# ScalarE's Silu table load moved to the last norm, and three splits around the last attention group placed elsewhere

### Which function is being tuned?

```python
# per batch entry: x, ctx 128 x 512; 32 heads of 128; FF = 1376; all float32
n = layernorm(x)
xq = rmsnorm(n) * ln_weight
q, k, v = xq @ w_q.T, ctx @ w_k.T, ctx @ w_v.T          # 512 -> 32 x 128
score = q @ k.T + position_bias                          # per head
p = softmax(where(mask, score, -inf))                    # zero where masked
x = x + (n + (p @ v) @ w_out.T)
m = layernorm(x)
gate, up = (m @ Wg.T) * ag, (m @ Wu.T) * au
out = x + ((silu(gate) * up) @ Wd.T) * ad
```

### What was edited?

Three things change. The small `Silu` activation on `warm`, ahead of which ACT loads the table of that function, moves from behind the last group's exponentials to behind the last attention step, ahead of the copies `xT_hi` of the last norm. ACT gets one more call of `fill()`, between its copy of the second half of `pt` and its copies of `at_hi` of the last group. The counts move: ACT now makes three pieces instead of four after the copy of `at_hi` of group 6, one in the new place, and two behind the last group's copies as before; DVE makes none instead of one behind the last group's probabilities, and two instead of one behind its copy of the first half of `pt`.

```diff
 HI_FILL = [0, 0, 0, 1, 3, 1, 1, 2, 0, 0, 2, 2, 0, 0, 2, 0, 2, 1, 1, 0, 2, 2, 1, 0, 1, 2, 1, 3, 0, 2, 0, 0, 4, 0, 0,
-           0, 1, 1, 2, 1, 3, 0, 0, 3, 0, 0, 3, 0, 2, 0, 2, 0, 4, 0, 2, 4, 4, 0, 4, 0, 4, 0]
-LO_FILL = [0, 0, 0, 2, 2, 2, 4, 2, 0, 4, 2, 5, 1, 2, 4, 0, 1, 3, 4, 0, 4, 3, 1, 4, 2, 2, 1, 1, 1, 2, 3, 1, 3, 2, 0,
+           0, 1, 1, 2, 1, 3, 0, 0, 3, 0, 0, 3, 0, 2, 0, 2, 0, 3, 0, 1, 2, 4, 4, 0, 4, 0, 4, 0]
+LO_FILL = [0, 0, 0, 2, 2, 2, 4, 2, 0, 4, 2, 5, 1, 2, 4, 0, 1, 3, 4, 0, 4, 3, 1, 4, 2, 2, 0, 1, 2, 2, 3, 1, 3, 2, 0,
            2, 1, 1, 3, 1]
...
                     elif what == "values":
                         if g == G - 1:
                             take_probs(g)
+                            fill()
                         take_values(g)
                         fill()
...
                     elif what == "scores":
                         exponentials(g)
-                        if g == G - 1:
-                            act.activation(warm[:, :], minus_half[:, :], ACT.Silu).then_inc(act_warm, 1)
                         fill()
...
+            act.activation(warm[:, :], minus_half[:, :], ACT.Silu).then_inc(act_warm, 1)
             for c in range(DC):
                 act.wait_ge(x_turned, c + 2)
                 act.activation(xT[0][:, c, :], NORM_BANK[c][:, 0:S], ACT.Copy).then_inc(x_hi, 1)
```

### What did one profiled run look like?

The page is one execution under the profiler, slowest core; times in us unless marked ns, Lnnn a source line. Parts: engine busy times, 40 slices in busy tenths (PEclk is TensorE's granted clock), DMA queues, the critical chain, the costliest instruction groups (busy, mean ns, idle before and its releaser), DMA issues.

```text
span 156.6 us, 2266 instructions; the slowest of 8 cores (155.2 to 156.6 us)
## 1 busy us (share of the span) xinstructions
PE 148.6 (95%) x809; PEld 126.0 (80%) x809; DVE 124.7 (80%) x154; ACT 118.1 (75%) x214; POOL 18.2 (12%) x24
## 2 busy tenths in 40 slices
PE   6499998999999999999999999999999899999993
PEld 6499587768888888888888888898888677889872
DVE  0022506996997999999789998989995999999992
ACT  3100217999899999999699989899999849949720
POOL 1005003005300040030302100022000005000000
PEclk9959999999999999999999999999999999999999
DMA  4999999999999999999999999999999999994001
GB/s 121 231 306 328 324 316 371 345 323 339 380 312 351 359 322 337 340 351 352 339 306 332 310 310 370 335 352 331 324 382 229 327 339 337 350 155 152 0 0 67
DMA packets 8041, 46.01 MB, mean 294 GB/s; under 512 B 896, under 2 KB 1152, under 8 KB 3424
## 3 DMA queue, kind: packets, MB, share of 16 engines
q1 hardware_dynamic: 8032, 45.89, 89.3%
HBM read 45.62 MB, written 0.26 MB: 293 GB/s over the span
## 4 chain that ended last, share of the span: by engine, by line
PE 61%; DVE 16%; DMA 12%; ACT 4%; SPq 3%; issue 2%; ACTq 0%
PE bank L723 47%; DMA raw<-in_wv 12%; DVE w_lo L533 10%; PE bank L904 3%; PE bank L894 3%; PE bank L926 3%; ACT w_hi L378 2%; PE bank L855 2%; SPq L305 2%; PE bank L913 2%; DVE negmax L553 1%; DVE sc L551 1%; DVE at_lo L572 1%; DVE pr L559 1%; SPq L296 1%
## 5 line engine op out<-in xcount | busy, mean ns | idle before, releaser
L533 DVE TENSOR_TENSOR w_lo<-raw,w_hi 128x1024 fp32r<-128x1024 f32 (+1 forms) x52 | 62.4, 1236 | 9.0 <-ACT w_hi L378 8.7
L378 ACT ACTIVATE w_hi<-raw 128x1024 fp32r<-128x1024 f32 (+1 forms) x52 | 51.1, 1033 | 4.0 <-DMA raw<-in_wv 2.7
L723 PE MATMUL bank<-w_hi,cT_hi 128*128 128x512 f32 x56 | 22.8, 408 | 0.0
L343 POOL TENSOR_TENSOR bias<-bias,maskadd 128x512 f32<-128x512 f32 x8 | 12.9, 1607 | 78.8 <-DMA bias<-in_bias 78.8
L723 PE MATMUL bank<-w_hi,cT_lo 128*128 128x512 f32 x56 | 21.9, 391 | 0.0
L723 PE MATMUL bank<-w_hi,xT_hi 128*128 128x512 f32 (+1 forms) x52 | 20.4, 393 | 0.0
L533 DVE TENSOR_TENSOR w_lo<-first,w_hi 128x1024 fp32r<-128x1024 f32 x16 | 19.0, 1218 | 1.4 <-ACT w_hi L378 1.2
L723 PE MATMUL bank<-w_hi,xT_lo 128*128 128x512 f32 (+1 forms) x52 | 19.3, 380 | 0.0
L378 ACT ACTIVATE w_hi<-first 128x1024 fp32r<-128x1024 f32 x16 | 16.2, 1061 | 0.0
L723 PE MATMUL bank<-w_lo,cT_hi 128*128 128x512 f32 x56 | 15.2, 390 | 0.0
L723 PE MATMUL bank<-w_hi,at_hi 128*128 128x512 f32 x36 | 14.6, 405 | 0.0
(11 more groups left out here) (96 smaller groups left out, 234.4 us busy)
## 6 DMA issues: line engine op xcount, KB each, us to landing
raw<-in_wq SPq DMA_DIRECT2D x7, 1024.0 KB, 23.1
raw<-in_wo SPq DMA_DIRECT2D x7, 1024.0 KB, 22.5
raw<-in_wv SPq DMA_DIRECT2D x6, 1024.0 KB, 19.7
raw<-in_wk SPq DMA_DIRECT2D x4, 1024.0 KB, 22.3
bias<-in_bias SPq DMA_DIRECT2D x8, 256.0 KB, 22.5
first<-in_wv SPq DMA_DIRECT2D x2, 1024.0 KB, 20.9
first<-in_wk SPq DMA_DIRECT2D x2, 1024.0 KB, 22.6
first<-in_wgu SPq DMA_DIRECT2D x2, 1024.0 KB, 18.7
```

The lines of the kernel that those rows point to most:

```text
L343: pool.tensor_tensor(bm[g % BIAS][:, :, :], bm[g % BIAS][:, :, :], maskadd[:, :, :].broadcast_to([P, HG, S]), ALU.add).then_inc(bm_ready, 1)
L378: act.activation(part_of(w_hi, item, piece), part_of(raw, item, piece), ACT.Copy, scale=scale)\
L533: dve.tensor_tensor(part_of(w_lo, item, piece), part_of(raw, item, piece), part_of(w_hi, item, piece), ALU.subtract).then_inc(lo_ready, 1)
L723: return pe.matmul(dst, stationary[part][0:rows, c, :], chunk_of(ring, item, c, cols), start=first, stop=last)
```

### What were the times without the change?

| what | value |
|---|---|
| time, median of 2 runs | 158.7 us (158.33 to 159.06) |
| profiled execution: its own time | 158.39 us |
| profiled execution: span of the slowest core | 156.6 us |
| spans of the 8 cores | 155.2 to 156.6 us |
| PE, PE weight load, DVE, ACT, GpSimd busy | 95%, 80%, 80%, 75%, 12% |
| DMA | 46.01 MB, mean 294 GB/s |
| chain that ended last, by engine | PE 61%, DVE 16%, DMA 12%, ACT 4% |
| chain from 123.40 to 127.78 us | PE alone (values and output projections) |
| chain from 128.88 to 154.03 us | PE alone |
| granted TensorE clock, 112 to 136 us | 1.00 in each of six stretches |

### What did the forecast say?

The prediction took PE, busy 95% of the span, to bound this stretch, and counted its 0.64 us wait for DVE's copy of pt as the whole gain: 158.05 us, range 157.4 to 158.8 us, no change by the 2% bound.

### Faster or slower?

Change in run time: -0.73%.

The changed kernel takes 157.6 us in the median of its runs, and the kernel before, run beside it, 158.59 us. The ratio of the two is 0.9927, with a 95% interval of 0.9908 to 0.9945: a gain of 1.16 us (0.87 to 1.46 us, each worked out as 158.59 us times one less the ratio). The interval excludes zero, and the gain is within the 2% bound. A few executions of either kernel (176 us or more) ran on one die at a lower granted clock and are left out of the ratio, which is that of the means of the others, 157.57 us over 158.73 us, and not of the two medians.

The account below looks back on a forecast made before the run.

Parts of the forecast that it names:

- PE's wait ahead of the values goes: Ahead of the last group's values PE stands still 0.64 us for DVE's late copy of pt; the change removes this wait.
- DVE copies pt 1.3 to 1.8 us sooner: DVE's copy of pt, ending at 123.30 us before, comes at about 121.5 us, ahead of PE's need at 122.76 us.
- The sum is the whole wait of 0.64 us and no more: Total gain forecast: PE's 0.64 us of idle time ahead of the last group's values, with nothing further to win.
- PE has no other idle time here that the change touches: Reason given for limiting the gain to 0.64 us: in this stretch PE, busy 95% of the span, has no other affected wait.
- DVE's copy of pt as the one gate: Ahead of the last group's values, PE's 0.64 us wait was put down to DVE's copy of pt, ending at 123.30 us.
- The extra ACT split ahead of at_hi costs nothing: ACT's added split of 1.0 us fills the 0.60 us ahead of at_hi and the time ACT wins before.
- The way to the other side: If ACT's copy of pt's second half stays at 123.20 us, at_hi and the last projection start 0.4 us later: 159.1 us.
- The load fits before xT_hi: The moved table load runs from about 126 to 127.4 us, inside ACT's 2.40 us of idle time before xT_hi.
- Nothing behind the norm takes the gain back: After the norm everything runs 0.64 us earlier in PE's order, with neither a weight nor a buffer expected to hold it back.

### Why was the prediction right in its direction and range, and short in its sum?

**The main cause.** PE reaches the last group's values before their inputs are there. The gates are two copies: DVE's of the first half of `pt`, and ACT's of `v`. In the kernel before both ended at 123.30 us on the slowest core, 0.54 us behind the end of PE's previous product, and within 0.01 us of each other on all sixteen cores of its two profiles. Both were late because of ACT: the Silu table load with its activation took 1.52 us of ACT ahead of four splits, DVE, which had two splits to make ahead of its copy of `pt`, waited 1.53 us for the first of ACT's, and the copy of `v` stood behind the fourth. The change takes the load away from there. With that alone, and all splits at their old places, the kernel took 157.85 against 159.09 us (ratio 0.9907, 0.9877 to 0.9937), and PE's time from the last transposed probabilities to the norm's keep-running products (the PE stretch) fell from 6.83 us, in some executions 7.4 us, to 5.95 us on every core, as with the whole change. Moving the splits alone gave 157.94 us (0.9919, 0.9895 to 0.9943), but left 6.1 to 6.7 us: on seven cores the copy of `v` was still late, and on all of them the moved ACT split, late as well, held back `at_hi`. The timed runs alone can't tell the two apart; the stretches can. The two parts don't add up: the load's suffices, and the splits' alone brings 0.77 us of 0.89 to 1.49 us. More work on ACT ahead of the gates was not measured. On top of the load's move the splits add slack: with the whole change `v` is ready 1.3 to 1.9 us ahead of the end of PE's previous product, with the load alone 0.4 to 1.0 us.

**PE's wait ahead of the values goes, right.** The forecast took the 0.64 us of idle time that the profile shows ahead of the last values, and no such wait is left on any of the eight cores after.

**DVE copies pt 1.3 to 1.8 us sooner, right.** The copy ended at 122.88 us on a core whose PE ran 1.27 us later, so 1.69 us sooner than the 123.30 us of before, and it now waited for PE's transposes and no longer for ACT.

**"The sum is the whole wait of 0.64 us and no more": this term was mis-sized.** The measured gain is 1.16 us (0.87 to 1.46 us), nearly twice the forecast, and the time came out inside the stated range since that was wide enough for either. Two things were missing. First, on a core like the one read, the stretch shrank by 0.89 us: 0.64 us of idle time, 0.17 us of the overlap between products that a stop loses, and 0.08 us in the values' own row (1.13 us behind a stop, 1.05 us without one). The Trainium skill, "TensorE: Matmul & The Clock Gate", in the part "What happens when you issue a matmul", step 5, says that the drain of one product overlaps the fill of the next, so that only an isolated one pays for its drain; the traces agree, with products of 0.39 us that start 0.23 us apart. Second, the wait is not the same in every execution. Call the lag of DVE the time from PE's start on the transposes of the probabilities of group 6, the last but one, to DVE's start on masking the last group's scores. In the first profile seven of eight cores had a lag of 1.9 us and a stretch of 6.83 us; the eighth, with 2.51 us, took 7.43 us. A second profile of the same kernel had all eight cores at 2.5 us and 7.4 us; there PE also waited for DVE's `at_lo` of group 6, ahead of two earlier products, so that the forecast's "PE has no other idle time here that the change touches" fails on these cores. With the change the stretch is 5.95 us at every lag. So a core gains 0.89 us in the best case of before and 1.49 us in the worst, and the measured 1.16 us lies between them. In the traces the lag follows four DVE splits that take 5.13 us or up to 5.74 us, by how they meet GpSimd's addition of the mask to the last bias, which waits for a DMA: one split beside it took 2.33 us, and 1.22 us alone. No run varies this, and how often the kernel before meets either lag in its timed runs wasn't measured.

**DVE's copy of pt as the one gate: incomplete.** The forecast followed the name in the bracket. ACT's copy of `v` ended in the same hundredth of a microsecond and was not seen. With one DVE split moved behind the copy of `pt` the copy was ready 1.7 us before ACT's `v`, and the time didn't move (1.0008, 0.9985 to 1.0030). With one ACT split moved behind `v` the copy of `pt` held PE in its place (1.0025, 0.9998 to 1.0052). The forecast came out on the right side because the table load stands ahead of both gates, which for this step is luck: it had looked at one of them.

**The extra ACT split ahead of at_hi costs nothing, right.** After it ACT still waited 0.56 us for PE. The way to the other side that the forecast gave (the copy of the second half of `pt` stays late, and the split pushes `at_hi` back) shows in small in the run that moved the splits and left the load at its old place: `at_hi` started right behind the split with no idle time, and from the values to the norm's keep-running products PE took 4.36 to 4.39 us on seven cores, where the kernel before took 4.19 to 4.21 us and the whole change 4.11 to 4.13 us.

**The load fits before xT_hi, right.** It was expected at about 126 us and came at 127.25 us on a core whose PE ran 1.27 us later, so at the same point. 0.87 us of idle time were left there, and from the norm's transposes to the last DVE piece of the chain both kernels took 25.17 us. The Trainium skill, "ScalarE: Activation LUTs", section "What ACT_TABLE_LOAD costs", gives 1283 ns for the load and about 1380 ns for a drain with it. The load agrees (1.28 us); the drain doesn't show here, where the load with its activation cost ACT 1.52 us in all, and the measurement decides.

**Nothing behind the norm takes the gain back, right.** The 25.17 us are the same in both kernels, and no core of either is outside 25.13 to 25.18 us.

### What carries over to other kernels?

Where a wait ends, look for every operand that comes ready in the same moment, and not only for the one that the profile names; here moving work off one of two equal gates gained nothing (ratios 1.0008 and 1.0025), and moving what stood ahead of both, a table load of 1.28 us, gained at once (0.9907). A one-time cost such as a table load is best put into idle time that its engine has anyway, and both its old and its new place are to be read from that engine's timeline. Price a wait by the distance of two fixed events around it, and on all cores of more than one profile, as the bracket alone was 0.64 us where the kernel lost 0.9 to 1.5 us.

### What did the runs show that was not expected?

- Two profiles of the same kernel can stand in different phases of its engines: DVE lagged PE by 1.9 us on seven cores of the first and by 2.5 us on all eight of the second, at a granted clock of 0.989 or more in both. In the traces the difference goes with a row of DVE splits at about 106 us, where a split beside one GpSimd addition took 2.33 us in place of 1.22 us. A change that adds slack can be worth more than one profile shows.
- A wait of PE that grows by 0.6 us needn't show in the bracket that one looks at: it grew there from 0.64 to 0.78 us, and the rest was ahead of the two products before and within their row.
- "issue" as the releaser of a PE row stood for a real wait, up to 1.2 us, for an ACT copy that had ended 0.1 us before.
